# Issuing the transfers of rows of maxima from SyncE in place of ACT

**Profiler page.** How to read it: one execution, slowest core, us unless ns; L and a number is a source line. 1 busy time by engine, 2 the same in 40 slices (tenths; PEclk the granted TensorE clock), 3 DMA queues, 4 the chain that set the end, 5 groups by cost and what they waited for, 6 DMA issues and landing times.

```text
span 583.0 us, 10164 instructions
## 1 busy us (share of the span) xinstructions
PE 512.4 (88%) x2770; PEld 312.0 (54%) x2770; DVE 379.9 (65%) x1083; ACT 305.7 (52%) x755; POOL 251.6 (43%) x428
## 2 busy tenths in 40 slices
PE   1999789899899899999798699899888868999991
PEld 1556344445445445545445363453442758999990
DVE  7351678678688578778478557887842346555652
ACT  2723146736737636737634743475672444666650
POOL 7343046345255245354245114556620016777441
PEclk9975589999999899999999988999978779999996
DMA  5059925817707807618606520468251001153113
GB/s 170 19 133 293 310 58 136 206 23 173 191 6 172 196 2 179 139 22 193 155 10 153 128 53 3 109 138 327 59 152 40 1 15 37 57 157 123 51 52 121
DMA packets 43446, 66.52 MB, mean 114 GB/s; under 512 B 14912, under 2 KB 27456, under 8 KB 43168
## 3 DMA queue, kind: packets, MB, share of 16 engines
q1 hardware_dynamic: 40384, 60.59, 40.2%
q0 software_dynamic: 2496, 5.15, 2.7%
q10 hardware_dynamic: 512, 0.13, 0.1%
HBM read 26.10 MB, written 16.99 MB: 74 GB/s over the span
## 4 chain that ended last, share of the span: by engine, by line
PE 63%; DVE 14%; DMA 7%; issue 6%; SPq 4%; ACT 4%; POOL 1%; ACTq 0%; DVEq 0%; POOLq 0%
PE bank L1407 12%; PE bank L1442 11%; PE bank L1428 9%; PE bank L1335 5%; PE bank L1647 5%; DVE m L1016 4%; DMA stack<-mrow 3%; DVE bank L1021 3%; PE bank L1639 3%; SPq L443 2%; PE bank L1339 2%; ACT probs L791 2%; PE bank L1626 1%; DMA stack<-content 1%; PE bank L1632 1%
## 5 line engine op out<-in xcount | busy, mean ns | idle before, releaser
L791 ACT ACTIVATE probs<-bank 128x512 f32<-128x512 f32 (+3 forms) x384 | 171.6, 491 | 144.8 <-PE bank L1428 142.3
L1407 PE MATMUL bank<-stack 120*128 120x512 f32 (+2 forms) x384 | 152.3, 406 | 16.7 <-DVE m L1021 8.1
L1428 PE MATMUL bank<-stack 121*128 121x512 f32 (+2 forms) x384 | 153.0, 429 | 7.5 <-DMA stack<-mrow 4.7
L680 POOL TENSOR_SCALAR_AFFINE_SELECT probs<-probs 128x128 f32<-128x128 f32 x256 | 73.6, 300 | 142.7 <-ACT probs L791 140.3
L1407 PEld LDWEIGHTS bank<-stack 120*128 120x128 f32 x384 | 74.9, 196 | 100.7 <-DVE m L1021 40.3
L1016 DVE TENSOR_REDUCE m<-bank 128x1 f32<-128x512 f32 x128 | 88.0, 688 | 20.6 <-PE bank L1407 19.9
L1428 PEld LDWEIGHTS bank<-stack 121*128 121x128 f32 x384 | 72.1, 196 | 53.6 <-ACT probs L791 31.3
L1021 DVE CUSTOM_DVE_ANT_0 bank<-bank,mask 128x128 f32<-128x128 f32 (+3 forms) x128 | 62.4, 506 | 34.7 <-PE bank L1407 33.9
L1442 PE MATMUL bank<-probs,vals 128*9 128x512 f32 (+3 forms) x768 | 83.7, 515 | 0.1
L1021 DVE CUSTOM_DVE_ANT_0 bank<-bank,mask,m 128x128 f32<-128x128 f32 (+3 forms) x128 | 71.0, 555 | 14.8 <-PE bank L1407 6.3
L1261 DVE TENSOR_TENSOR hid<-bank,sg 128x352 f32<-128x352 f32 x46 | 24.1, 523 | 34.9 <-ACT sg L908 33.2
(11 more groups left out here) (173 smaller groups left out, 725.5 us busy)
## 6 DMA issues: line engine op xcount, KB each, us to landing
stack<-rot_kh SPq DMA_DIRECT2D x64, 128.0 KB, 2.4
stack<-rot_qh SPq DMA_DIRECT2D x64, 128.0 KB, 2.4
stack<-content SPq DMA_DIRECT2D x16, 384.0 KB
stack<-rot_kl SPq DMA_DIRECT2D x32, 128.0 KB, 2.4
content<-probs SPq DMA_DIRECT2D x8, 512.0 KB, 5.4
stack<-rot_ql SPq DMA_DIRECT2D x32, 128.0 KB, 2.5
gu_in<-gate_up SPq DMA_DIRECT2D x8, 352.0 KB, 6.0
slot_x<-empty SPq DMA_DIRECT2D x4, 520.0 KB, 4.4
```

The lines of the kernel that those rows point to most:

```text
L680: pool.affine_select(out=tri_p, in_=tri_p, compare_op=ALU.is_ge, fill=0.0, base=0, pattern=[[1, P]], channel_multiplier=-1).then_inc(maske ...
L791: act.activation(probs[c][:, j, p_off(c, kt):p_off(c, kt) + width], ST[(before(c, j) + kt) % len(ST)][:, at:at + width], ACT.Exp, scale=SC ...
L1407: pe.matmul(MX[n % len(MX)][:, 0:width], qs[p][0:QK, j, q0:q0 + P], ks[p][0:QK, j, k0:k0 + width], start=True, stop=True).then_inc(mx_done, 1)
L1428: pe.matmul(ST[n % len(ST)][:, 0:width], ks[p][0:QK + 1, j, P * kt:P * kt + P], qs[p][0:QK + 1, j, q0:q0 + width], start=True, stop=True). ...
```

**Old kernel.**

- time, median of 3 runs: 581.44 us (580.46 to 584.54)
- the profiled execution's own time: 584.87 us
- its span, mean granted clock: 583.0 us, 0.918

**Computes.**

```python
q = jnp.concatenate([q_content, q_rope], axis=-1)      # 8 + 32 features per head
k = jnp.concatenate([k_content, k_rope], axis=-1)
scores = jnp.einsum('bhqd,bhkd->bhqk', q, k) * scale
scores = jnp.where(causal[None, None], scores, -jnp.inf)
attn = jax.nn.softmax(scores, axis=-1)
out = jnp.einsum('bhqk,bhkd->bhqd', attn, v)
...
x = x + attention(layernorm(x)) @ W_o
x = x + moe(layernorm(x))                               # top 2 of 8, silu(g) * u, down
```

**Modification.**

`max_row` moves from ACT's program to SyncE's, where `ROWS` says at which (step, half) which row of maxima is issued (the flag: a row of the next unit). Two other transfers of SyncE change places by one step.

```diff
+ROWS = {(0, 1): (2, False), (1, 0): (3, False), (2, 1): (4, False), (3, 1): (5, False), (5, 0): (6, False),
+        (6, 1): (7, False), (7, 0): (0, True), (7, 1): (1, True)}
...
+            def max_row(v, m):
+
+                c, j = m // HG, m % HG
+                sp.wait_ge(mrow_ok, 8 * v + m + 1)
+                sp.dma_start(qs[v % 2][QK:QK + 1, j, CH * c:CH * c + CH].bitcast(F32),
+                             mrow[:, j % 2, :].bitcast(F32)).then_inc(ld_m[j], 16)
...
+            for m in range(2):
+                max_row(0, m)
...
                     for h in range(2):
-
+                        m, nxt = ROWS.get((s, h), (None, False))
+                        if m is not None and not (nxt and last):
+                            max_row(u + 1 if nxt else u, m)
 
                         n = 2 * s + h - 5
                         if 0 <= n < 2 * HG and not last:
...
-                    if (u, s) == (G + 1, 7):
+                    if (u, s) == (G + 1, 6):
                         sp.wait_ge(y1_ok, NC)
                         sp.dma_start(y1_d, x1[0]).then_inc(y1_st, 16)
...
-                    if (u, s) == (UNITS - 1, 6):
+                    if (u, s) == (UNITS - 1, 7):
 
                         sp.wait_ge(scattered, 16 * 2 * TB)
...
-            def max_row(v, m):
-
-                c, j = m // HG, m % HG
-                act.wait_ge(mrow_ok, 8 * v + m + 1)
-
-                act.dma_start(qs[v % 2][QK:QK + 1, j, CH * c:CH * c + CH].bitcast(F32),
-                              mrow[:, j % 2, :].bitcast(F32)).then_inc(ld_m[j], 16)
-
...
             for m in range((LEAD - 2) // KT):
                 max_copy(0, m)
-                max_row(0, m)
...
-                        for ago in (2, 1):
-                            at, k0 = divmod(SLOTS * s + k - ago, SLOTS)
...
-                                if ago == 2:
-                                    max_row(u + 1 if nxt else u, m)
-                                else:
-                                    max_copy(u + 1 if nxt else u, m)
+                        at, k0 = divmod(SLOTS * s + k - 1, SLOTS)
+                        _, _, m, nxt = plan(at, k0)
+                        if m is not None and not (nxt and last) and (at >= 0 or u > 0):
+                            max_copy(u + 1 if nxt else u, m)
```

**Forecast.** The prediction took PE to set the pace in the attention units. It summed 581.4 - 2 - 4 + 7 + 4 + 1 = 587.4 and forecast 587.5 us, with a range of 578 to 598 us.

**Outcome.** The kernel now needs 3.7% more time.

The changed kernel takes 603.24 us (median of 4, 601.75 to 605.97) against 582.95 us before (median of 4, 580.46 to 584.54): a ratio of 1.037, 95% interval 1.032 to 1.042. It is slower by about 20 us by the medians, and outside the range that was forecast. Each run further on was compared with the kernel before as timed beside it (medians 581.85 or 583.01 us), and the ratios leave out executions in the slower state, so they are not the exact quotients of the medians.

A forecast was written before the change was run, and what follows sets the result against it.

The forecast's parts named there:

- the three places named: Losses: row 7 behind rotary transfers 7 us, store and read of attn 4 us, last unit's rows 3 and 4 1 us.
- What bounds the kernel: Attention units: PE sets the pace, busy 43 to 44 of each 45 us at clock 1.00, ACT about 28.
- The 2 us of gain forecast for ACT: ACT's queue: 64 issues of 0.58 us, 37 us in all, go; PE waits little for ACT, so 2 us gain.
- Fewer waits for rows of the next unit, 4 us of gain: Score matmuls' 4.7 us of waits may shrink, as SyncE issues next-unit rows ahead of that unit's large loads: 4 us gain.
- Row 7 behind the last rotary transfers, 7 us: Row 7 leaves some 2 us later on SyncE; PE stands roughly 1 us in each of seven units: 7 us lost.
- Store and read of attn behind the row of the next unit, 4 us: Where attn is read back, SyncE waits for next unit's row 1; both move about 5 us, second transposes later: 4 us lost.
- The weights of the experts ahead of rows 3 and 4 of the last unit, 1 us: Last unit: rows 3 and 4 come behind 4.4 MB of expert weights in SyncE's queue: 1 us lost, an estimate.
- 6 us of gains: Gains booked: 2 us from ACT's freed issues and 4 us from shorter waits of score matmuls for rows of maxima.

The follow-up runs named there:

- the mended kernel: Changed kernel with row 7 ahead of the last rotary transfers, store and read of attn ahead of the rows, first two rows on ACT again: 582.41 us, ratio 1.000.

**Why the prediction was wrong.**

The prediction gave 587.5 us, slower by 1%, with 598 as the upper end; 603.2 us was measured. The direction was right, and so were two of the three places named, though not their sizes; a place ahead of the first unit was missed, and so was a smaller one in the sixth unit.

- **What bounds the kernel.** PE was said to set the pace in the attention units. The runs fit that: with the orders mended and ACT freed of 62 of its 64 issues of 0.58 us, the kernel took 582.4 us, ratio 1.000 to before. The 2 us of gain forecast for ACT did not show in the time. Whether they were there is open: at the end of the sixth unit that kernel's trace was 2.0 us ahead of the one before, and a store that SyncE issued late, behind a row and three rotary transfers, then made PE wait 7.1 us where it had waited 3.4.
- **Fewer waits for rows of the next unit, 4 us of gain.** The waits themselves went, as forecast: before, three of 0.8, 1.4 and 1.7 us stood at the starts of units, and after there are none. But the sum booked them at full price, and in the mended kernel, where the waits for rows had fallen from 4.7 to 0.9 us, the time did not fall; the wait behind that late store had grown by 3.7 us.
- **Row 7 behind the last rotary transfers, 7 us.** The mechanism was right; its size was the main step that failed. PE was to stand roughly 1 us in each of seven units. The prediction's own figures (row 7 leaves near 279.5 us, lands 2 us later, its step begins near 280) give 1.5 us, some 10 us in all and not 7. Measured were 1.2 to 2.7 us in six units, 10.7 us in all. And the sum priced the stands alone. Behind one of 1.9 us the granted clock fell from 1.00 to 0.50, and PE did 20 matmuls in 5 us where it does 28 to 30. With row 7 issued one half step earlier, ahead of those transfers, the kernel took 592.4 us, 10.8 us less, and the clock stayed at 1.00 from 80 to 280 us. With row 7 alone moved to SyncE it took 589.9 us, 8.1 us more than before.
- **Store and read of attn behind the row of the next unit, 4 us.** The delay itself was right: the second transposes came 8.1 us after the first, in place of 4.0. Its price was again too small. With store and read ahead of the row the kernel took 595.25 us, 8.0 us less: the second transposes came 3.4 us after the first, and the clock, 0.67 and then 0.50 behind that wait, was at 1.00 in the 10 us from 300 us on.
- **The two rows ahead of the first unit.** The prediction had no term for them. Issued behind 512 KB stores on SyncE's queue, the first landed so late that the first score matmul began 2.5 us later. With them on ACT again the kernel took 599.2 us. Their share is not settled: 4.1 us by the medians of that run, about 3 us between the kernels with two and with three places mended (ratios 1.006 and 1.000).
- **A store of 512 KB in the sixth unit.** The prediction had no term for it either. The change issues it one step earlier, but behind row 7 and the last rotary transfers, and DVE and then PE wait for it: 5.3 us, where PE waited 3.4 before. No run mends this place alone; the delay of the changed kernel's trace was 19.0 us ahead of it, 20.8 us behind it and 18.4 us at the end of the seventh unit, so little of it lasted there.
- **The weights of the experts ahead of rows 3 and 4 of the last unit, 1 us.** Nothing to speak of was lost there; the delay against the kernel before is 18.4 us at the end of the seventh unit and 19.2 us at the last row of the eighth, with one wait for a row 7 of 1.2 us between.

The main cause of the outcome is that SyncE's queue is worked in order and was already full at the ends of units. Row 7 behind three rotary issues, and the store and read of attn behind a row not yet there, make up some 18 us of the 20: with both mended the kernel took 585.6 us, ratio 1.006 (1.002 to 1.009), against 1.037 (1.032 to 1.042). The forecast fell short because the stands were sized too small and priced without the clock, and because 6 us of gains were booked that the time never showed. How much of each place is clock and how much is standing was not measured apart; in the traces of before and after PE's waits for rows and for attn grew by 12.7 us (9.7 and 3.0) and its busy time by 8.2 us.

**What to carry to other kernels.**

Before a small transfer that an engine waits for is moved to another queue, draw up that queue's program at the tightest place: count the issues ahead of it (0.6 us each in these traces), and ask which of the issues behind it now wait for its data. A queue with much idle time in all can be full just where the slack is short. Price a stand of the bounding PE by more than its length, if the windows of the profile show a lower granted clock behind some stands of that size. Here the whole loss went by moving the row ahead of transfers that nothing waited for, the store and read ahead of the row, and two rows off a queue full of large stores. When a mend brings back only the old time, compare the two traces step by step: the gain may have been there and been lost again behind another entry of the same queue.

**What the runs showed of the hardware.**

A stand of PE of 1.9 us was followed by a window of 5 us at a granted clock of 0.50, while a stretch of the kernel before with a wait of 1.4 us in it stayed at 1.00. Between these lengths it went either way: 0.66 behind a wait of 1.70 us, 1.00 behind one of 1.60 us. A row of 2 KB landed 1.7 to 1.8 us after its issue began behind 128 KB transfers in one queue (matmul at 156.63 after an issue at 154.82), but 6.6 us after it behind stores of 512 and 256 KB, against 4.7 to 5.0 us from ACT's own queue beside the same stores. From ACT's queue, just after two transfers of 520 and 455 KB had begun to be issued from SyncE's, it took 4.6 us. And taking 62 issues, some 36 us of queue time, off an engine with 28 us of work in 45 came with no change of the whole that the runs could tell from 1.000 (0.996 to 1.005), though a later store took back what was gained ahead of it.
